# Attention scores issued per piece, three pieces ahead of the values, in an eight-core transformer block kernel

## The edit

`scores` takes one piece and issues its matmuls alone: two row groups, two key blocks each, and one signal at the end. Scores of pieces 0 to 2 are issued at once; from then on the values of piece p are followed by the scores of piece p+3, which wait for exponential p, the last reader of their two banks. The number of matmuls and their operands stay the same, as do the order of the turns among the last values and everything behind `turn(1)`.

```diff
-            def scores(u):
-
-                c, jp = u // 2, u % 2
+            def scores(p):
+
+                c, jp, half_rows = p // 4, p // 2 % 2, p % 2
+                if p >= PBUF:
+                    pe.wait_ge(exp_done, p - PBUF + 1)
+                if p == 4:
+                    pe.wait_ge(qT_act, 1)
                 for jj in range(2):
-                    for r in range(4):
+                    for r in (2 * half_rows, 2 * half_rows + 1):
                         rows = slice(32 * r, 32 * (r + 1))
-                        last = nc.tensor.matmul(score_banks(2 * u + r // 2)[:, r % 2, jj], keys[rows, c, 2 * jp + jj, :],
+                        last = nc.tensor.matmul(score_banks(p)[:, r % 2, jj], keys[rows, c, 2 * jp + jj, :],
                                                 qT[rows, c, :], start=True, stop=True, tile_position=(32 * r, 0),
                                                 skip_group_check=True)
-                        if jj == 1 and r % 2 == 1:
-                            last.then_inc(score_done, 1)
+                last.then_inc(score_done, 1)
...
             pe.wait_ge(keys_taken, 2)
             pe.wait_ge(qT_dve, 1)
-            scores(0)
-            pe.wait_ge(exp_done, 1)
-            scores(1)
-            values(0)
-            values(1)
-            pe.wait_ge(qT_act, 1)
-            pe.wait_ge(exp_done, 3)
-            scores(2)
-            values(2)
-            values(3)
-            pe.wait_ge(exp_done, 5)
-            scores(3)
-            values(4)
-            values(5)
-            turn(0)
-            values(6)
-            turn(1)
-            values(7)
+            for p in range(PBUF):
+                scores(p)
+            for p in range(PIECES_A):
+                values(p)
+                if p + PBUF < PIECES_A:
+                    scores(p + PBUF)
+                if p == 2 * VS - 1:
+                    turn(0)
+                elif p == 2 * VS:
+                    turn(1)
             keep_warm(3, 1)
             turn(2)
```

## What the kernel has to compute

```python
x = x + tanh(g_xattn[0]) * long_conv(ctx, ctx, layernorm(x))          # L0 mixer
x = x + tanh(g_ffn[0])   * ternary_ffn(layernorm(x))                  # L0 FFN, weights quantized to -1, 0, 1
x = x + tanh(g_xattn[1]) * attention(layernorm(x), ctx, Wq, Wk, Wv)   # L1: the stage of this change
x = x + tanh(g_ffn[1])   * moe(layernorm(x), ...)                     # L1 FFN, 16 experts and a shared one

def attention(x, ctx, ...):        # 32 heads of 8
    q, k = rmsnorm(q), rmsnorm(k)                                     # per head
    scores = einsum('bhnd,bhmd->bhnm', q, k) * 8 ** -0.5
    return einsum('bhnm,bhmd->bhnd', softmax(scores), v)
```

## Where the time went without the edit

| | before |
|---|---|
| time, median of 3 runs | 87.88 us (87.67 to 88.19) |
| the profiled execution's own time | 87.4 us |
| its span (slowest core, number 6) | 85.6 us (all cores: 83.0 to 85.6) |
| granted TensorE clock of core 6 | 1.000 |
| PE / DVE / ACT busy | 91% / 43% / 40% of the span |

### Profiler output for the unedited kernel

One profiled execution on the slowest core, in us unless ns is written; L12 is line 12 of the kernel. 1 busy time (PEld: TensorE's weight loads), 2 busy tenths in 40 slices (PEclk: granted clock), 3 DMA queues, 4 the chain that ended last, 5 costly groups with the idle time before them and its releaser, 6 DMA issues.

```text
span 85.6 us, 1500 instructions; the slowest of 8 cores (83.0 to 85.6 us)
## 1 busy us (share of the span) xinstructions
PE 77.5 (91%) x581; PEld 62.5 (73%) x581; DVE 36.5 (43%) x102; ACT 33.9 (40%) x76; POOL 10.8 (13%) x28
## 2 busy tenths in 40 slices
PE   5879499999999969995999999999999999999970
PEld 5768298588899969974657976676768676779850
DVE  0220769579725975440036865442224040423120
ACT  5020254600791492436686123336062442435300
POOL 7020600445334500000000200000000000000000
DMA  1979999999999999999971000000000000000001
GB/s 36 192 179 354 323 301 312 317 326 334 352 342 362 299 348 329 337 345 350 339 284 77 0 0 0 0 8 0 0 0 0 0 0 0 0 0 0 0 0 61
DMA packets 3318, 13.93 MB, mean 163 GB/s; under 512 B 496, under 2 KB 880, under 8 KB 2544
## 3 DMA queue, kind: packets, MB, share of 16 engines
q1 hardware_dynamic: 3312, 13.84, 50.1%
HBM read 13.71 MB, written 0.13 MB: 162 GB/s over the span
## 4 chain that ended last, share of the span: by engine, by line
PE 75%; DMA 8%; DVE 6%; ACT 4%; issue 2%; SPq 1%; POOL 1%
PE ps L949 24%; PE ps L975 12%; DMA lags<-in_lags 8%; PE ps L732 6%; PE ps L820 5%; PE ps L755 5%; PE ps L880 3%; PE ps L965 3%; PE ps L746 3%; PE ps L848 3%; PE ps L771 2%; ACT pexp L460 2%; PE ps L894 1%; PE ps L765 1%; PE ps L738 1%
## 5 line engine op out<-in xcount | busy, mean ns | idle before, releaser
L949 PE MATMUL ps<-wpair,xr 128*128 128x352 f32 x64 | 20.2, 461 | 0.0
L949 PEld LDWEIGHTS ps<-wpair,xr 128*128 128x128 f32 x64 | 11.6, 190 | 5.3
L732 PE MATMUL ps<-ones 128*128 128x128 f32 x78 | 12.8, 316 | 1.1 <-DVE ones L561 1.1
L732 PEld LDWEIGHTS ps<-ones 128*128 128x128 f32 x78 | 11.7, 228 | 1.3 <-DVE ones L561 1.1
L975 PE MATMUL ps<-wpair,gt 128*128 128x256 f32 x44 | 10.8, 379 | 0.0
L975 PEld LDWEIGHTS ps<-wpair,gt 128*128 128x128 f32 x44 | 8.2, 190 | 2.0
L689 DVE TENSOR_TENSOR pr<-ps,s 128x352 f32<-128x352 f32 x8 | 4.2, 524 | 10.5 <-PE ps L949 10.5
L482 ACT ACTIVATE sg<-pr,rs3sq 128x352 f32<-128x352 f32 x8 | 4.7, 590 | 8.1 <-DVE pr L689 8.1
L540 DVE TENSOR_TENSOR weighed_s<-ps,lags 128x1024 f32<-128x1024 f32 (+7 forms) x8 | 5.5, 751 | 4.3 <-POOL lags L367 3.4
L699 DVE TENSOR_TENSOR gg<-sg,prob 128x352 f32<-128x352 f32 x8 | 4.2, 526 | 7.1 <-ACT sg L482 6.9
L393 ACT ACTIVATE tern<-wf 128x682 fp32r<-128x682 f32 (+1 forms) x6 | 4.8, 801 | 4.3 <-DMA wf<-in_w 4.3
(11 more groups left out here) (150 smaller groups left out, 108.2 us busy)
## 6 DMA issues: line engine op xcount, KB each, us to landing
wpair<-in_pairs SPq DMA_DIRECT2D x6, 1088.0 KB, 24.0
wpair<-in_pairs SPq DMA_DIRECT2D x2, 960.0 KB, 18.9
wf<-in_w SPq DMA_DIRECT2D x4, 341.0 KB, 8.5
wf<-in_w SPq DMA_DIRECT2D x2, 384.0 KB, 11.3
ctxp<-in_wkv SPq DMA_DIRECT2D x1, 640.0 KB, 10.5
wshared<-in_shared SPq DMA_DIRECT2D x1, 608.0 KB, 29.9
lags<-in_lags SPq DMA_DIRECT2D x1, 576.0 KB, 6.8
kbd<-in_apart SPq DMA_DIRECT2D x1, 320.0 KB, 7.1
```

Of the source, the lines that this page charges most:

```text
L732: nc.tensor.matmul(ps[:, bank, 0:cols].rearrange("p (r n) -> p r n", n=P), ones, ones.unsqueeze(1).broadcast_to([P, cols // P, P]), start= ...
L949: last = nc.tensor.matmul(hbank(c, w)[:, 0:HE if c == SHARED else C2], a, b, start=n == 0, stop=n == len(terms[w]) - 1)
```

## Measured

Run time went up by 1.4%.

| | before | after |
|---|---|---|
| time, median | 87.89 us (87.67 to 88.19, 4 runs) | 89.09 us (88.75 to 89.44, 4 runs) |
| ratio to before, 95% interval | | 1.0135 (1.0076 to 1.0194) |
| the profiled execution's own time | 87.4 us | 89.37 us |
| its span (slowest core) | 85.6 us (core 6) | 87.6 us (core 7) |
| PE / DVE / ACT busy | 91% / 43% / 40% | 90% / 42% / 39% |

The account below looks back on a forecast made before the run. TensorE was taken as the limit after the first three pieces: values 5 near 45.1 against about 44.0 before, less 0.3 us for overlapping latency, so about 0.7 us added: 88.6 us, range 87.3 to 89.3.

Parts of the forecast that it names:

- the waits for the exponentials: Start of the score stage: TensorE idle 0.67 us in the first turn of 1.45 us; the change takes that wait away.
- the first exponential can start a little earlier: Start of the score stage: with pieces issued singly, the first exponential can start a little before 39.62.
- a piece alone holds the array as long as a pair: Scores of a single piece: two row groups, four matmuls in each, 0.65 us from first score to first value.
- one step is 1.0 us: After the first three pieces: 0.65 us of scores plus about 0.35 us for 8 value matmuls with change-over; TensorE limits.
- 0.3 us can be taken off: Deduction from the added stage time: 0.3 us, as the wider gaps may be partly latency that overlaps.
- The sum itself: Values 0 near 40.2, values 5 five steps later near 45.1, against about 44.0 before; less 0.3, about 0.7 us added.
- the tail and the experts move with the stage: Behind values 5: the tail and the expert stage, which TensorE bounds, shift by the same time as values 5.
- The prediction's other side: Scores limited by issue, about 0.03 us each: piece 0.42 us, step 0.77 us, kernel 87.5 us with exponentials back to back.

## Review

### Why the prediction was right

It forecast a slowdown by 0.7 us to 88.6 us (87.3 to 89.3) from TensorE's row groups, and gave a slowdown of over 0.5% a chance of 0.55; the kernel took 89.09 us, 1.2 us more (ratio 1.0135, 1.0076 to 1.0194).

The main cause: the scores of a piece (four heads, eight matmul instructions) use two of TensorE's four groups of 32 rows, and its value matmuls use all rows. Eight score instructions of a piece alone take 0.71 us, where before sixteen over four groups took 0.73 us, and the first value starts 0.65 us after the first score in either case. Before, pieces were scored in pairs that shared such a block; after, each of pieces 3 to 7 stands between values and pays 0.65 us by itself. Of this, about 0.46 us is the row group's (four instructions, one after the other) and 0.19 us the change-over to the values with its latency: two, four and eight instructions in a group gave 0.42, 0.65 and 1.08 us. With the changed issue order but two pieces side by side, the stage lasts 6.12 us from the first score to the last values, against 7.62 us in the changed kernel and 6.41 us before, and the kernel takes 87.36 us beside 87.51 us for the kernel before.

Point by point ("values 0" are the value matmuls of piece 0; a step is one piece's values and the scores of another):

- That the change takes the waits for the exponentials away, and that the first exponential can start a little earlier: right in part. The exponential didn't start earlier, 0.75 us after the first score in both kernels, and it freed TensorE at 1.40 us in both; what changed is that TensorE scored piece 2 too in that time, and values 0 start at 1.40 us instead of 2.06. After that TensorE doesn't wait for ScalarE. The later waits that went were about 0.45 us: before, values 0 to the third pair's scores and values 2 to the fourth pair's took 0.84 and 0.75 us, where sixteen values and the change-over alone take 0.57 us, as measured with pieces side by side.
- That a piece alone holds the array as long as a pair: right, 0.65 us. It is the row group and not the number of instructions. With half of the scores left out (two instructions in each of two groups) it was 0.42 us; with all eight in one group, 1.08 us, each at full clock. With the two pieces of a pair merely issued one after the other, and no values between, they overlapped fully (0.74 us for both), and the kernel took 87.83 us, ratio 0.999 to before. "TensorEngine Tiling (Array Packing)" in the Trainium skill, section "Tiling Modes", says that different tiles load and multiply in parallel; the trace agrees, with sixteen instructions in 0.74 us over four groups against eight in 0.71 us over two.
- That one step is 1.0 us, and TensorE the limit: right. 1.00 us (41.34 to 42.34 on the slowest core), 0.65 for the scores and 0.35 for eight values with the change-over.
- That 0.3 us can be taken off, as the gaps may be partly latency that overlaps: this failed, and it is the larger reason why 0.7 us was forecast instead of 1.2. None of the step was hidden: all five took the full 1.00 us. The same page of the Trainium skill, in the same section, says that a change of the tiling mode drains TensorE; the trace agrees in that the weight loads pause at each such change, 0.20 us behind the values and 0.13 us behind the scores (41.86 to 41.99).
- The sum itself was also rounded down twice: 40.2 and five steps of 1.0 is 45.2, not 45.1, and 1.1 less 0.3 is 0.8, not 0.7. From its own terms and without the deduction it comes to +1.2 us; the traces have +1.21.
- That the tail and the experts move with the stage: right. Values 5 to values 7 took 1.24 us before and 1.23 after, and from the first score to the first expert matmul 10.73 and 11.94 us, the same 1.21 us as in the stage.

So the balance, from the moment at 1.40 us when the first exponential frees TensorE in both kernels, is: five lone score blocks instead of three shared ones, 5 x 0.65 - 3 x 0.65 = +1.30 us; five blocks of eight values with change-over instead of two of sixteen and one of eight without, 5 x 0.35 - (2 x 0.57 + 0.21) = +0.40; waits removed, -0.45. That sums to +1.25 us, against 1.21 measured. Of the 1.70 us added, 0.92 us (2 x 0.46) is time of the row groups and 0.78 us (2 x 0.19 + 0.40) is change-overs, nearly half. The prediction had both inside its 1.0 us a step. The change-overs alone would not have made the kernel slower: in the run with half of the scores left out, which kept them all and had two instructions in a group instead of four, the stage lasted 6.28 us at full clock, against 6.41 us before. That a piece of eight instructions spread over all four groups would do the same was not run.

The prediction's other side, that scores are limited by their issue at 0.03 us an instruction, would have made a lone piece 0.42 us. It took 0.65, as long as a pair with twice the instructions.

### What to carry to other kernels

When small matmuls run side by side in row or column groups, the unit to schedule is a full set of groups. Splitting it to free a wait leaves groups idle if anything that uses the whole array is issued between the parts; here each lone half cost as much as the whole, 0.65 us. Each extra turn between scores and values costs its change-overs too, here 0.32 us. If the wait is worth removing, issue ahead in neighbours that fill the array together, and first compare the waits that go (0.45 us here) with the TensorE time that the finer steps add (1.70 us).

### What else the runs showed of the hardware

TensorE's granted clock fell in two kernels whose score stage filled the array less. With all scores of a piece in one of four row groups, the clock went from 1.00 to 0.50 (1.2 GHz) within about 2.3 us of the first score on the slowest core, with matmuls under way in all of that time; it fell within the stage on all eight cores, and the kernel took 100.92 us. With half of the scores left out, cores 1 and 7 were at 0.50 from about 40 to 50 us and had spans of 88.3 and 88.2 us, while cores 0, 3 and 4 kept the full clock and had 82.4 to 82.9 us. In the profiled executions of the kernel before and of the changed kernel no core slowed in the stage: it lasted 6.41 and 7.63 us on all eight. So a share of "PE busy" of 1 doesn't say that the clock is safe. Each of the two kernels ran once, and the clock also fell outside this stage, in the changed kernel to 0.68 over the first 20 us of core 7. That the poorly filled array is the reason is thus a guess; what decides it on one core and not on another was not isolated.
